# Routing lists: the odd rows' value parts gathered by VectorE, the even rows' by ScalarE

### What is the reference?

```python
def route(x, routing_token, num_tokens, k_eff):
    s = jnp.einsum('bnd,rd->brn', x, routing_token)[:, 0]
    scores = coor_descent(s, k_eff)
    sel_scores, sel_idx = jax.lax.top_k(scores, num_tokens)
    ...
    return (sel_scores, sel_idx)

sq, iq = route(x, rt_q, NQ, min(NQ * FETCH_K, SEQ))        # NQ = 512
skv, ikv = route(x, rt_kv, NKV, min(NKV * FETCH_K, SEQ))   # NKV = 1024
xq = x[batch_idx, iq]
xkv = x[batch_idx, ikv]
routed_out = heavy_attn(xq, xkv, skv, ...)
```

### Which lines change?

The gather of the odd row's value parts moves from ScalarE to VectorE, behind the two one-hots of the trip. The new semaphore `odd_moved` tells TensorE of it. ScalarE's remaining gather, of the even row, waits for the even row's product of the trip before (`r2 * 2 - 1`) instead of the odd one's. VectorE also waits once for its own `r_what`.

```diff
-        wide_made = sem("r_wide_made")
+        wide_made, odd_moved = sem("r_wide_made"), sem("r_odd_moved")
...
                 def lists_of_two(r2):
                     for par in range(2):
                         pe.wait_ge(hot_made, r2 * 2 + par + 1)
-                        pe.wait_ge(what_moved, r2 * 2 + par + 1)
+                        pe.wait_ge((what_moved, odd_moved)[par], r2 + 1)
                         wait(pe, list_kept, r2 * 2)
...
                 def lists_of_two(r2):
-                    for par in range(2):
-                        row = r2 * 2 + par
-                        wait(act, list_made, r2 * 2)
-                        nc.scalar.activation(row_what[par][:, :, :, :],
-                                             what[:, :, :, columns(row * NCH, NCH)].rearrange("p m h t -> p t m h"),
-                                             ACT.Identity).then_inc(what_moved, 1)
+                    wait(act, list_made, r2 * 2 - 1)
+                    nc.scalar.activation(row_what[0][:, :, :, :],
+                                         what[:, :, :, columns(r2 * 2 * NCH, NCH)].rearrange("p m h t -> p t m h"),
+                                         ACT.Identity).then_inc(what_moved, 1)
...
                 v.wait_ge(wide_made, 2)
+                v.wait_ge(what_made, 1)
...
                                                 steps_wide[:, :, :], ALU.is_equal).then_inc(hot_made, 1)
+                    nc.vector.tensor_copy(row_what[1][:, :, :, :],
+                                          what[:, :, :, columns((r2 * 2 + 1) * NCH, NCH)].rearrange("p m h t -> p t m h")).then_inc(odd_moved, 1)
```

### Where does the old version spend its time?

The page is one execution under the profiler, slowest core; times in us unless marked ns, Lnnn a source line. Parts: engine busy times, 40 slices in busy tenths (PEclk is TensorE's granted clock), DMA queues, the critical chain, the costliest instruction groups (busy, mean ns, idle before and its releaser), DMA issues. The chain is left out here.

```text
span 4501.8 us, 94455 instructions
## 1 busy us (share of the span) xinstructions
PE 4197.3 (93%) x37156; PEld 3532.5 (78%) x37156; DVE 2888.0 (64%) x4994; ACT 1890.9 (42%) x4854; POOL 870.5 (19%) x661
## 2 busy tenths in 40 slices
PE   9688879999999999999999999569999999999999
PEld 9677757888888888878888888457878777777777
DVE  7788857776676667755555676746465564645545
ACT  6344324434344343434444333345344353444534
POOL 0122202222222222212222222210110101101101
PEclk9999979999999999999999999869999999999999
DMA  8779752222222222211212111220210202112010
GB/s 305 216 206 236 211 166 69 90 88 84 90 80 91 82 88 83 74 57 58 67 57 67 57 60 50 83 56 6 50 39 22 55 8 50 26 35 46 15 43 13
DMA packets 341120, 369.25 MB, mean 82 GB/s; under 512 B 22848, under 2 KB 220736, under 8 KB 340672
## 3 DMA queue, kind: packets, MB, share of 16 engines
q1 hardware_dynamic: 262336, 295.91, 22.0%
q0 software_dynamic: 12288, 33.56, 3.6%
q10 hardware_dynamic: 66048, 33.56, 2.7%
HBM read 236.60 MB, written 76.02 MB: 69 GB/s over the span
## 5 line engine op out<-in xcount | busy, mean ns | idle before, releaser
L1685 POOL TENSOR_TENSOR l_prob<-l_prob,l_inv 128x768 f32<-128x768 f32 x256 | 389.6, 1543 | 1695.2 <-DVE l_inv L1642 1695.2
L1236 ACT ACTIVATE l_prob<-l_ps_s,l_neg_max 128x192 f32<-128x192 f32 x1024 | 419.7, 442 | 7.5 <-DVE l_neg_max L1618 7.3
L2312 DVE TENSOR_REDUCE h_neg_max<-h_ps_s 128x1 f32<-128x1024 f32 x256 | 312.6, 1221 | 166.6 <-PE h_ps_s L2098 163.5
L2233 ACT ACTIVATE h_prob<-h_ps_s,h_neg_max 128x1024 f32<-128x1024 f32 x256 | 285.3, 1115 | 294.6 <-DVE h_neg_max L2315 294.6
L1618 DVE TENSOR_REDUCE l_neg_max<-l_ps_s 128x4 f32<-128x768 f32 x256 | 233.0, 951 | 236.7 <-PE l_ps_s L1005 217.7
L2110 PE MATMUL h_ps_t<-ident,h_prob 128*128 128x128 f32 x2048 | 272.7, 276 | 14.3 <-ACT h_prob L2233 13.9
L2110 PEld LDWEIGHTS h_ps_t<-ident,h_prob 128*128 128x128 f32 x2048 | 228.2, 140 | 62.6 <-issue 27.7
L2122 PEld LDWEIGHTS h_ps_o<-h_probs_t,ahead_then_values 128*64 128x64 f32 x4096 | 220.9, 137 | 43.1 <-issue 36.9
L2122 PE MATMUL h_ps_o<-h_probs_t,ahead_then_values 128*64 128x128 f32 x4096 | 251.8, 276 | 0.0
L2369 DVE COPY h_probs_t<-h_ps_t 128x512 f32<-128x512 f32 x256 | 176.7, 690 | 115.6 <-PE h_ps_t L2110 113.6
L1236 ACT ACTIVATION_READ_ACCUMULATOR l_prob<-l_ps_s,l_neg_max 128x1 f32 x1024 | 235.2, 230 | 0.0
(11 more groups left out here) (385 smaller groups left out, 11215.3 us busy)
## 6 DMA issues: line engine op xcount, KB each, us to landing
xin<-in_L_attn_x_dram SPq DMA_DIRECT2D x32, 1024.0 KB, 5.2
xg<-in_L_attn_x_dram SPq DMA_DIRECT2D x64, 512.0 KB, 9.5
toep_back<-taps_padded ACTq DMA_DIRECT2D x32, 1024.0 KB, 10.3
x<-xg SPq DMA_DIRECT2D x64, 512.0 KB, 7.8
l_xin<-x SPq DMA_DIRECT2D x128, 256.0 KB, 3.2
l_xres<-x SPq DMA_DIRECT2D x128, 256.0 KB, 3.1
l_val_side<-l_val SPq DMA_DIRECT2D x256, 128.0 KB, 3.1
out_dram<-l_res SPq DMA_DIRECT2D x128, 256.0 KB, 2.0
```

Source lines behind the costliest of these rows:

```text
L1236: last = nc.scalar.activation(prob[t % 2][:, h, pair, :], ps_s[:, h, pair, BOTH], ACT.Exp, bias=neg_max[:, t % 2, h, pair:pair + 1], accum ...
L1685: nc.gpsimd.tensor_tensor(mine, mine, spread(inv[:, t % 2, h, :], [1, PAIRS], [0, WIN + P]), ALU.mult).then_inc(p_normed, 1)
L2233: nc.scalar.activation(prob[i % 2][:, :].rearrange("p (a k) -> p a k", a=2), ps_s[i % 2][:, :, :], ACT.Exp, bias=neg_max[:, qt % 2, h:h + ...
L2312: nc.vector.tensor_reduce(at, ps_s[i % 2][:, :, :].rearrange("p a k -> p (a k)"), AX_X, ALU.max, negate=True).then_inc(max_step, 1)
```

### What were the times without the change?

| | before |
|---|---|
| median of three runs | 4503.43 us |
| lowest and highest | 4492.45 and 4507.45 us |
| the profiled execution's own time | 4503.52 us |
| its span in the profile | 4501.8 us |
| PE, DVE, ACT, POOL busy over the span | 93%, 64%, 42%, 19% |
| first and last TensorE instruction of the routing lists | 2911.7 and 2965.5 us |
| busy from 2912 to 2966 us: PE, DVE, ACT | 21.64, 23.23, 41.32 us |
| granted clock of TensorE there | 0.50 |

### What was expected?

ScalarE's gathers were taken to limit each trip and VectorE to end the routing-list stage. Seven trips of 1.21 us, 8.5 us, less 1.7 us for the last gather give 6.8 us less: 4496.6 us, range 4489 to 4507.

### Did it help?

About level: a run takes 0.18% less time than it did.

| | before | after |
|---|---|---|
| median, 20 runs each | 4502.99 us | 4493.48 us |
| lowest and highest | 4492.45 and 4507.45 us | 4485.64 and 4508.53 us |
| after to before | | 0.9982, 95% interval 0.9975 to 0.9988 |
| profiled execution: own time, span | 4503.52, 4501.8 us | 4492.46, 4490.7 us |
| the phase of the routing lists in it | 80.92 us | 72.25 us |

The phase is counted from the start of ScalarE's first operation, which fills `r_column_b` (2890.14 us before, 2894.13 us after), to the end of VectorE's last addition, which fills `list_factor` (2971.06 and 2966.38 us). The kernel is 0.18% faster; the interval is 5 to 11 us of 4503, and the phase's 80.92 - 72.25 = 8.67 us lie inside it. The two spans differ by 11.1 us; the other 2.4 us are outside the phase, where the program is unchanged: ahead of the phase the kernel after took 4.0 us more, behind it 6.4 us less.

A forecast was written before the change was run, and what follows sets the result against it.

The forecast's parts named there:

- What limits a trip: Routing-list loop: ScalarE's two gathers run one behind the other for 5.18 us of a 7.18 us trip; TensorE idles between rows.
- The gap is worth 1.21 us, a trip will take 5.97 us: Routing-list loop: with gathers side by side, TensorE's 1.21 us wait between even and odd rows closes; a trip falls from 7.18 us.
- VectorE's gather, estimated at 1.7 us: Odd row's gather on VectorE: no row has its duration; bounds were ScalarE's 2.59 us and 0.84 us.
- 3.2 us of room in each trip: Routing-list loop: the odd gather on VectorE has about 3.2 us before it delays anything.
- Only the last gather shows, and VectorE ends the phase: End of the list stage: last odd gather, before the weight parts, gives back 1.7 us; the last list stays hidden behind VectorE.
- The sum: Whole kernel: seven trips bring 8.5 us, the last gather takes back 1.7 us; net 6.8 us less, 0.15%.
- The slower way, a 5.2 us gather on VectorE: Trips 0.8 us longer, last gather adds 5.2 us: 11 us together, 4514 us in all; slower by over 0.3%: chance 0.03.

### Why was the prediction right in its mechanism and off in two sizes?

Main cause, shown: on the kernel's sixteen routing lists, made two to a trip in eight trips, TensorE no longer waits between the even and the odd row's matmuls. From the first matmul of the even row to the first of the odd one 2.59 us passed before, the pace of ScalarE's gathers; now it is 2.57 - 1.38 = 1.19 us (both rows' 32 matmuls in one line, less one row's 16), the pace of the matmuls themselves. ScalarE's other gather sets the start of each line: the idle time of TensorE ends with it alone. A trip went from 7.18 to 5.76 us. With the odd gather held back until the even product was done, and ScalarE as lightly loaded as in the changed kernel, a trip took 7.53 us and the whole became slower than before by a ratio of 1.0012 (1.0001 to 1.0022).

- **What limits a trip** (forecast: ScalarE's two gathers one behind the other, TensorE idle between rows). Right, as above.
- **The gap is worth 1.21 us, a trip will take 5.97 us.** The term that was mis-sized: a trip became 1.42 us shorter. The forecast read the idle time between the end of one row's matmuls and the start of the next. But an isolated line of 16 matmuls is shown 1.38 us long, and 32 in a row 2.57 us, so the second sixteen add 1.19 us. The 0.19 us at a line's end vanishes too when the next follows at once. Start to start gives it right: 2.59 - 1.19 = 1.40 us. Seven trips lie ahead of the last one-hot matrix, after which VectorE alone decides the end: 7 x 0.21 = 1.5 us more than forecast. The Trainium skill ("TensorE: Matmul & The Clock Gate", Step-by-step: what each phase is for) says that the drain of one matmul overlaps the fill of the next; the trace agrees, 2.57 us for 32 against 2 x 1.38 = 2.76 us, and ScalarE's copies of the two results, which start when a product is done, are 1.17 us apart. The Trainium skill also says ("Perfetto Trace Analysis", Tensor Engine Instruction) that a matmul's end in the profile is estimated, which is one more reason to count from starts.
- **VectorE's gather, estimated at 1.7 us.** It took 1.34 us and, behind the last one-hot matrix, delayed VectorE's next work (the low parts of the following phase's weights) by 1.25 us: 0.45 us better. It had 3.2 us of room in each trip by the forecast; made twice in a row, 2.7 us, it left the trip at 5.76 us.
- **Only the last gather shows, and VectorE ends the phase.** Right: VectorE's additions of the lists start at 2963.22, 4.48 us after the last list is there, as it makes the weight parts first. The last list came 5.6 us behind the seventh trip's end (2953.14 to 2958.74), where the forecast had 6.4 us without a row that gives it; nothing hung on it.
- **The sum.** Forecast was a gain of 8.5 - 1.7 = 6.8 us (seven trips less the last gather); the phase gave 7 x 1.42 - 1.25 = 8.7 us, and 8.67 us are read from the two traces. The two sizes erred the same way and make up the difference (1.5 + 0.45 us), so nothing cancelled by luck. The medians, 4502.99 and 4493.48 us, differ by 9.5 us, the ratio says 8.1 us (5 to 11). The forecast range, 4489 to 4507 us, would have held the old kernel's time too, so that the time fell into it says little; it is the phase that bears out the mechanism.
- **The slower way, a 5.2 us gather on VectorE**, did not come about: 1.34 us. ScalarE needs 2.59 us for the same elements and the same strides.

What stays open: with the loop made four times, the phases of old and new gathers differ by 42.2 us but the times by 32.3 us, and the new gathers' time was 1.0321 of the old kernel's (1.0304 to 1.0338) where 1.0288 was expected. The rest of the program varies by 9.4 us between the traces of all kernels run, more than the whole gain of the change, so how much of a gain in this phase arrives at the end is known only within the interval. Behind the lists much of that variation goes with TensorE's granted clock: 121.0 us at the lower level and 1530.7 us of length before the change, 107.8 and 1524.4 us after it, but 109.9 and 1526.5 us for the old gathers and 120.8 and 1533.9 us for the new ones with the loop made four times. Why the clock stays low for longer in one execution than in another isn't shown.

### What carries over to other kernels?

When a wait between two lines of matmuls is to be closed, take its worth from start to start, less the pace of a line that runs without a break, and not from the idle time the profile prints. When one engine makes two operands one behind the other, moving one of them pays by the gap it closes on the consumer and not by the busy time it takes off the producer; the receiving engine only has to be ready when the other operand's product is done, and its last piece is to be looked for at the end of the phase, where nothing hides it.

### What did the runs show of the hardware?

- The same strided gather of 128x1408 bf16 took 2.59 us on ScalarE and 1.34 us on VectorE. ScalarE spent 1.84 ns an element on it. Its two fills at the start of the phase (f32 in, bf16 out), 256 elements of `r_column_b` in 0.42 us and 2048 of `r_steps_wide` in 1.89 us, lie 0.82 ns an element apart. The Trainium skill ("ScalarE: Activation LUTs", What ACT_TABLE_LOAD costs) gives 0.833 ns an element behind a fixed part; these two fills agree, the gather at more than twice that does not. Neither stride nor type was varied alone, so which of them costs ScalarE the time isn't shown.
- VectorE's and ScalarE's gathers ran side by side from the same tile at no loss: 1.34 and 2.59 us together; with the odd gather held back until the even product was done, 1.34 and 2.58 us apart. Where VectorE's ran in part or wholly beside TensorE's matmuls it took 1.44 to 1.49 us, in both kernels where the two overlapped (the gather held back until ScalarE's was done, and the gather made twice); the cause wasn't tried.
- TensorE's granted clock was 0.50, its lower level of 1.2 GHz, through the loop before, and so it was after (2915.7 to 2958.5 us, TensorE busy for 20.5 of 42.8 us instead of 21.9 of 54.3): the closer lines did not raise it.
- TensorE's mean granted clock over the whole program differs between executions of the same kernel, and the time with it: of 20 executions of the kernel after, the two with a mean clock of 0.965 took 4485.64 and 4487.61 us, the one with 0.959 took 4508.53 us.
